# Four buffers for the GELU halves, eight pairs of waits swapped, and a redrawn order of steps

### What does this kernel compute?

```python
h = relu(layernorm(x)); x = x + L0(h, adj)     # 8-head masked attention, relu, Wo
h = relu(layernorm(x)); x = x + L1(h, adj)
h = relu(layernorm(x)); x = x + L2(h, adj)     # scores (h W attn) h^T, softmax, elu
h = relu(layernorm(x)); x = x + L3(h, adj)     # additive scores, softmax, elu

def L1(x, adj):
    for l in range(3):
        scores = leaky(si[:, :, None] + sj[:, None, :] + attn_b[l])
        attn = softmax(where(mask, scores, -inf))
        h = layernorm(x + attn @ x) * g1[l] + beta1[l]
        ff = gelu(h @ W1[l] + b1[l], approximate=False) @ W2[l] + b2[l]   # 256 -> 1024 -> 256
        x = layernorm(h + ff) * g2[l] + beta2[l]
    return x
```

### What does the change do?

`GH` and `GL` get four buffers each and move to the upper half of `PT`, so the first block's GELUs wait for the end of the first attention's products instead of the staged weights. At eight places with two or more waits their order is swapped; `seed` waits for its bank first, and the first `leaky` of a block waits for its scores before the small sums. The order string is redrawn, and nine numbers that place steps of the first attention change.

```diff
-QUADS_AT = (-1, 4, 8, 12, 14, 15, 20, 24, 27, 32)
+QUADS_AT = (0, 4, 8, 12, 14, 15, 20, 24, 27, 32)
...
-TOP_AT = (-5, 11, 18, 35)
+TOP_AT = (-5, 10, 18, 35)
...
-QK_0_AT = (-23, -13)
-V_0_AT = (-9, -7)
+QK_0_AT = (-21, -12)
+V_0_AT = (-13, -8)
...
-STAT_1_AT = -17
-NORM_1_AT = -7
+STAT_1_AT = -13
+NORM_1_AT = -6
...
+RING = 4
-MASKS_0_T_AT = -15
+MASKS_0_T_AT = -17
...
-ORDER = ("22222222020002022222020020222020022202222020022022201001111011011101011101100001",
-         "00110001011000000001011011011110101111101111011101001000010101110010101100111101",
-         "01100100001100000010000011000001101111100111110111110001111100000101010110010101",
-         "01111011100111100000000000100000000110011011101110111111111101011010010010000100",
-         "1000000001001101111110110111111111100100000110000101101101010101101011111111")
+ORDER = ("22222222020020022222022202022022220202002020002222201011011011011101011001110010",
+         "10101100000100000100010111011111001111101110101011011000010110110010010101111011",
+         "10011100000100100000000010001001110111001111111011101110011010000101101100101011",
+         "00111011101011010000000000010000100001011011111011011111111001111100010010000101",
+         "0000000010100111011110110111111111010100000101000101111010101001101011111111")
...
-        GH = arena[:, 1024:1536].bitcast(F16).rearrange("p (r n) -> p r n", r=2)
-        GL = arena[:, 1536:2048].bitcast(F16).rearrange("p (r n) -> p r n", r=2)
+        GH = arena[:, 6144:7168].bitcast(F16).rearrange("p (r n) -> p r n", r=RING)
+        GL = arena[:, 7168:8192].bitcast(F16).rearrange("p (r n) -> p r n", r=RING)
...
+                    pool.wait_ge(rstd_ready[s], u + 1)
                     pool.wait_ge(var_ready[s], 2 * (u + 1))
-                    pool.wait_ge(rstd_ready[s], u + 1)
...
+                pe.wait_ge(lo_ready[s], ND * TURN_OF[u] + c + 1)
                 pe.wait_ge(hi_ready[s], ND * TURN_OF[u] + c + 1)
-                pe.wait_ge(lo_ready[s], ND * TURN_OF[u] + c + 1)
...
+                        free.wait(f"P{t % 2}")
                         pe.wait_ge(p_ready[s], NT * use + t + 1)
-                        free.wait(f"P{t % 2}")
...
+                        free.wait("Y0")
...
+                        pe.wait_ge(glo_ready[s], NC * l + c + 1)
                         pe.wait_ge(g_ready[s], 2 * (NC * l + c + 1))
-                        pe.wait_ge(glo_ready[s], NC * l + c + 1)
                         w = slice(c * D, c * D + D)
                         for t in range(NT):
                             g = slice(t * P, t * P + P)
-                            last = mm3(YB[t // 2][:, (t % 2) * D:(t % 2) * D + D], GH[:, c % 2, g], GL[:, c % 2, g],
+                            last = mm3(YB[t // 2][:, (t % 2) * D:(t % 2) * D + D], GH[:, c % RING, g], GL[:, c % RING, g],
...
-                        act.wait_ge(yT_ready[s], ND * v + c + 1)
                         if c == ND - 1:
                             act.wait_ge(t_ready[s], ND * (l + 1))
+                        act.wait_ge(yT_ready[s], ND * v + c + 1)
...
+                            act.wait_ge(sT_ps, i + 1)
                             if i >= 2 * HG and i % HG == 0:
                                 act.wait_ge(pv_done, i // HG - 1)
-                            act.wait_ge(sT_ps, i + 1)
...
+                    act.wait_ge(z_ready[s], NT * use + 1)
...
-                    act.wait_ge(z_ready[s], NT * use + t + 1)
+                    if t:
+                        act.wait_ge(z_ready[s], NT * use + t + 1)
...
-                        act.wait_ge(w_lo, LO_DONE[W_DOWN])
+                        act.wait_ge(pv_done, NT * GROUPS)
                     for c in range(NC):
                         n = NC * l + c
                         act.wait_ge(up_ps[s], n + 1)
-                        free.wait(f"GH{c % 2}")
+                        free.wait(f"GH{c % RING}")
                         free.wait(f"G32{c % 2}")
-                        for dst in (GH[:, c % 2, :], G32[:, c % 2, :]):
+                        for dst in (GH[:, c % RING, :], G32[:, c % 2, :]):
                             nc.scalar.activation(dst, U[c % 2][:, :], ACT.Gelu,
                                                  bias=b1_col[:, l, c:c + 1]).then_inc(g_ready[s], 1)
                             yield
-                        free.by(f"GH{c % 2}", (down_done[s], n + 1))
+                        free.by(f"GH{c % RING}", (down_done[s], n + 1))
...
-                        free.wait(f"GL{c % 2}")
-                        v.tensor_tensor(GL[:, c % 2, :], G32[:, c % 2, :], GH[:, c % 2, :], ALU.subtract)\
+                        free.wait(f"GL{c % RING}")
+                        v.tensor_tensor(GL[:, c % RING, :], G32[:, c % 2, :], GH[:, c % RING, :], ALU.subtract)\
                             .then_inc(glo_ready[s], 1)
-                        free.by(f"GL{c % 2}", (down_done[s], n + 1))
+                        free.by(f"GL{c % RING}", (down_done[s], n + 1))
...
+                        dve.wait_ge(el_ready[s], n)
                         dve.wait_ge(ex_ready[s], n)
-                        dve.wait_ge(el_ready[s], n)
```

### What does the profiler show before the change?

The page is one execution under the profiler, slowest core; times in us unless marked ns, Lnnn a source line. Parts: engine busy times, 40 slices in busy tenths (PEclk is TensorE's granted clock), DMA queues, the critical chain, the costliest instruction groups (busy, mean ns, idle before and its releaser), DMA issues. The chain is left out here.

```text
span 446.3 us, 7623 instructions; the slowest of 8 cores (443.2 to 446.3 us)
## 1 busy us (share of the span) xinstructions
PE 380.8 (85%) x2674; PEld 241.7 (54%) x2674; DVE 312.9 (70%) x911; ACT 248.4 (56%) x452; POOL 104.3 (23%) x126
## 2 busy tenths in 40 slices
PE   4899999999898199989488999949999998999585
PEld 4443243263237077746376665637676575768473
DVE  5697873726526957586898568689835749879877
ACT  2333455544972484546757464677645444765775
POOL 4320330423200145730514510032300302020100
PEclk9898999999999679999869999988999999999999
DMA  7357949763000043120003000000000000000002
GB/s 200 131 130 186 285 64 255 119 171 95 0 1 2 0 48 114 29 96 1 0 1 49 0 1 2 0 1 0 3 1 0 1 0 2 1 0 1 2 1 95
DMA packets 22661, 23.34 MB, mean 52 GB/s; under 512 B 7120, under 2 KB 18528, under 8 KB 22368
## 3 DMA queue, kind: packets, MB, share of 16 engines
q1 hardware_dynamic: 18288, 19.57, 15.4%
q0 software_dynamic: 4208, 3.28, 5.4%
q10 hardware_dynamic: 128, 0.02, 0.0%
HBM read 22.96 MB, written 3.15 MB: 58 GB/s over the span
## 5 line engine op out<-in xcount | busy, mean ns | idle before, releaser
L1698 DVE TENSOR_TENSOR arena<-g_full,arena 128x512 f16<-128x512 f32 x48 | 35.5, 740 | 51.2 <-ACT g_full L1377 49.7
L1377 ACT ACTIVATE arena<-U,b_col 128x512 f16<-128x512 f32 x48 | 33.0, 687 | 61.8 <-issue 31.9
L417 POOL TENSOR_TENSOR rstd<-ve,minus_half 128x4 f32<-128x4 f32 x20 | 20.9, 1047 | 167.0 <-DVE mean_neg L556 167.0
L1240 ACT ACTIVATE arena<-U 128x512 f32<-128x512 f32 x64 | 35.9, 596 | 34.3 <-PE U L824 34.3
L434 PE MATMUL Y<-weights_hi,arena 128*128 128x256 f16 x192 | 52.3, 272 | 1.9 <-DVE arena L1698 0.9
L436 PE MATMUL Y<-weights_hi,arena 128*128 128x256 f16 x192 | 52.3, 273 | 0.0
L435 PE MATMUL Y<-weights_lo,arena 128*128 128x256 f16 x192 | 52.3, 273 | 0.0
L1047 PE MATMUL P<-ident,probs 128*128 128x128 f32 x160 | 27.3, 302 | 25.9 <-DVE arena L1645 16.9
L434 PE MATMUL G<-arena 128*128 128x256 f16 x160 | 45.3, 283 | 2.6 <-DVE arena L1742 1.7
L435 PE MATMUL G<-arena 128*128 128x256 f16 x160 | 45.3, 283 | 0.0
L436 PE MATMUL G<-arena 128*128 128x256 f16 x160 | 45.1, 282 | 0.0
(11 more groups left out here) (272 smaller groups left out, 914.0 us busy)
## 6 DMA issues: line engine op xcount, KB each, us to landing
arena<-in_L_gnn_W SPq DMA_DIRECT2D x5, 1024.0 KB, 6.6
weights_hi<-in_L_gnn_W POOLq DMA_DIRECT2D x6, 512.0 KB, 7.7
qk_parts<-arena SPq DMA_DIRECT2D x8, 256.0 KB, 5.5
arena<-qk_parts SPq DMA_DIRECT2D x12, 128.0 KB, 2.8
x<-in_x SPq DMA_DIRECT2D x2, 512.0 KB, 8.1
z<-in_adj SPq DMA_DIRECT2D x1, 1024.0 KB, 10.8
probs<-in_adj SPq DMA_DIRECT2D x1, 1024.0 KB, 7.1
mask_self<-in_L_gnn_W SPq DMA_DIRECT2D x1, 1024.0 KB, 12.6
```

What stands on the lines that cost most here:

```text
L417: nc.gpsimd.tensor_tensor(rstd[:, s, :], ve[:, s, :], minus_half[:, :], ALU.pow)\
L1240: nc.scalar.activation(PT[:, i % (2 * HG), :], U[i % 2][:, :], ACT.Exp, scale=SCALE)\
L1377: nc.scalar.activation(dst, U[c % 2][:, :], ACT.Gelu, bias=b1_col[:, l, c:c + 1]).then_inc(g_ready[s], 1)
L1698: v.tensor_tensor(GL[:, c % 2, :], G32[:, c % 2, :], GH[:, c % 2, :], ALU.subtract)\
```

### How fast was the old version?

| what | value |
| --- | --- |
| median of 3 runs | 447.99 us (447.43 to 448.03) |
| the profiled execution: time | 448.0 us |
| its span, first to last instruction, slowest core | 446.3 us |
| spans of the 8 cores | 443.2 to 446.3 us |
| TensorE busy | 380.8 us (85%) |
| VectorE busy | 312.9 us (70%) |
| ScalarE busy | 248.4 us (56%) |
| GpSimd busy | 104.3 us (23%) |
| mean granted TensorE clock, 8 cores | 0.953 to 0.961 |

### Faster or slower?

Run time stayed within half a per cent, down by 0.46%.

The changed kernel took 445.56 us (median of 4 runs, 444.52 to 445.84), before 447.97 us: ratio 0.9954, 95% interval 0.9936 to 0.9971. Measured again, beside other runs of before, it was 0.9979 (0.9962 to 0.9995), with a median of 446.4 us. Some executions take 3% or more longer, with a lower granted clock on cores of one die; they are left out of this time and of all ratios. So the change makes the kernel faster, by 0.2 to 0.5%.

A forecast was written before the change was run, and what follows sets the result against it. TensorE was taken to bound the kernel, busy 46.77 of 50 us in the feed-forward layers. Buffers 1.2 us and order 1 us, 2.2 us off 447.99 us, gave 445.8 us, range 442.2 to 449.2 us.

The forecast's parts named there:

- 1.2 us for the buffers: GELU halves: four buffers end ScalarE's wait for the down-product two chunks back; 1.2 us of at most 1.7 us gained.
- 1 us for the order: Redrawn order string: can touch 18.8 us of TensorE's long stops from 100 to 300 us; a twentieth, 1 us, gained.
- a ceiling of 1.7 us: Most the buffers alone are worth on the path, as TensorE stood 0.9 and 0.8 us for the GELU halves.
- Its way to a slower kernel: GELUs running ahead keep ScalarE from the other stream's probabilities, or the moved stop brings one more clock dip: 450.4 us.
- The clock: Clock at 0.75 from 150 to 175 us costs 4.8 us; a shorter stop before it might save a little, counted 0.
- the swapped waits: Eight swapped waits move no work; counted as 0.
- the new wait at the start: First GELU's wait for the end of all attention products, which end long before it: adds no wait.

### Why was the prediction right, and where it was not?

The main cause of the faster time is the number of buffers for the GELU halves. Four buffers alone, with order, places and waits as before, took 0.9927 of the time (443.89 against 447.43 us; 3.3 us by the ratio); the same new place with only two buffers took 1.0002. The change as a whole shows only 0.9954, and 0.9979 when measured again, because its redrawn order takes 2.1 to 3.2 us back. With the order string of before and all else as changed, the kernel took 0.9908 of the time.

**The total.** The forecast was 445.8 us, faster; measured were 445.56 us. That it lies so close is in good part luck: two of its terms were wrong and cancelled in part. Forecast were 1.2 us for the buffers and 1 us for the order; measured were 3.3 us of gain and 2.1 to 3.2 us of loss. For taking 1.2 us out of a ceiling of 1.7 us the prediction gave no reason. Its way to a slower kernel, 450.4 us, lay outside its own range, which ended at 449.2 us.

**The buffers: mechanism right, size wrong.** The step said that four buffers take away ScalarE's wait for the down-product two chunks back, and that this is worth at most 1.7 us because TensorE stood only 0.9 and 0.8 us for the halves. The wait did go: 22.6 us over the span before, no row of it with four buffers. But 1.7 us was no ceiling; the kernel gained 3.3 us. The step counted only TensorE's waits for the halves themselves. A late GELU also holds the bank `U`, and the turn of another block stood 1.0 us for it before. These 2.7 us went, but other waits grew, and TensorE's idle time between the first and the last GELU became only 1.3 us shorter (23.0 to 21.7 us on one core). And the step left out that a low stretch of the clock became shorter: near 220 us it was low for 10.2 us on all eight cores before and with two buffers in the new place, and for 6.8 us on all eight with four. From first to last GELU the kernel became 5.2 us shorter, 198.0 to 192.9 us, but 1.2 us of that is work that now lies behind the last GELU. With up to 1.0 us from the clock, 1.7 us of the 5.2 us are explained by no row. So that the number of buffers gives the 3.3 us is shown by the two runs; the way from the GELUs to the time is known only in part.

**The clock: counted 0, was a term.** The prediction looked at the fall from 150 to 175 us and put nothing down. With four buffers alone that fall stayed at 13.7 us on all eight cores, so this 0 held. The fall that changed was the next one, near 220 us: 3.4 us less at half speed, of which 1.4 us lay inside a wait of TensorE and cost nothing. The other 2.0 us are worth up to 1.0 us.

**The order: wrong sign.** The step took a twentieth of 18.8 us of long stops of TensorE as gain, because few steps of the string moved. In fact 120 of its 396 places differ, 61 of them in the second and third of its five lines, of which the step said nothing. On the stops it was right, and too careful: with all else as changed, the redrawn string made them 2.3 us shorter over the span of one core, 31.8 to 29.5 us. What it left out was elsewhere: on GpSimd, the order put the second stream's norm ahead of three of four weight subtractions, so the copy of the next weights was issued at 181.4 us (172.2 us in the kernel before, same core), and their subtraction (5.1 us) came right in front of a power that VectorE and then TensorE wait for, and beside small operations of VectorE. On one core VectorE took 5.4 us longer to reach the result that TensorE needs: some 1.0 us of it was the wait for the power, the rest its own operations, which ran up to 14 times as long beside GpSimd (0.16 to 2.23 us). TensorE stopped up to 4.9 us in seven of eight cores. With those GpSimd steps put back and all else as changed, the kernel took 440.61 us, where the changed one took 446.4 us beside it. The prediction looked at TensorE, ScalarE and VectorE; for GpSimd, 23% busy, it asked nothing. Its sentence on a slower kernel expected a late engine and one more fall of the clock. Such a fall came, near 200 us on five of eight cores, but with GpSimd's work and not with GELUs that run ahead.

**Places and waits: right.** Nothing was put down for the new places of the first attention's steps, and 0 for the swapped waits; alone they measured 0.9995 and 0.9990, each with 1 in its interval. That the new wait at the start adds nothing was right too: 1.0002 with two buffers in the new place.

### What carries over to other kernels?

A wait that costs the bottleneck little in its own rows can still be worth more when it is removed: add the waits for everything that the late engine holds, then look at how much of it other waits take over, and compare each low stretch of the clock, counting only the part in which the engine has work. A ruler between two instructions also needs a count of the work between them. When an order that all engines share is redrawn, list for the least busy engine, too, which long background steps now stand in front of a small result that others wait for or beside small operations of VectorE, and when the transfers that they release are issued. Where one engine's wait ends with data from memory, compare all cores: their spread shows a race that the slowest core's page hides. A total that comes out as forecast says little about its terms; only the parts run one by one showed that these two were wrong.

### What did the runs show of the hardware?

A small VectorE operation can take many times its length beside GpSimd. The 128x4 product at L1729 took 2.23 us on core 3 of the changed kernel, from 198.42 to 200.65 us; GpSimd's addition on `x` ran from 198.29 to 200.62 us. On core 0, where the two didn't meet, the same product took 0.16 us. Of the four dot products ahead of it (L1555), three took 1.36 to 1.37 us each beside the weight subtractions; with the order of before three of the four ran with GpSimd idle and took 0.41 us each. The Trainium skill, page "SBUF — State Buffer", section "SBUF: two separate sides", says that a VectorE operation with two SBUF inputs and a GpSimd operation that reads SBUF share a port pair as an exclusive lock: whichever starts first holds it for the whole instruction, and the other is fully blocked. The trace agrees: VectorE's operation ends 0.03 us behind GpSimd's.

Near 220 us the clock was low for either 10.2 or 6.8 us, with no value between: 10.2 us on all eight cores of the kernel before, of that with two buffers in the new place and of that with only the waits changed, 6.8 us on all eight with four buffers. In the other kernels both values occur; with only the places changed two of eight cores have 6.8 us, and the time did not move (0.9995). About half of each such stretch lies inside the wait of TensorE that it begins in, and costs nothing.
